# A two-layer network on eight cores: the order of all steps, rearranged

**Profile.** One profiled execution on the slowest core, in us unless ns is written; L12 is line 12 of the kernel. 1 busy time (PEld: TensorE's weight loads), 2 busy tenths in 40 slices (PEclk: granted clock), 3 DMA queues, 4 the chain that ended last, 5 costly groups with the idle time before them and its releaser, 6 DMA issues.

```text
span 201.2 us, 5251 instructions; the slowest of 8 cores (199.5 to 201.2 us)
## 1 busy us (share of the span) xinstructions
PE 189.1 (94%) x1840; PEld 159.7 (79%) x1840; DVE 164.2 (82%) x581; ACT 144.2 (72%) x401; POOL 80.7 (40%) x110
## 2 busy tenths in 40 slices
PE   7858999999999989899998999999999999999991
PEld 6747887899679987667685967877675999999990
DVE  1459999898999679989999889898892598769863
ACT  3366776856797505899769899969999477756752
POOL 3069313592252341620001200743313756958740
PEclk9999999999999999999999999999999999999999
DMA  5898000899914942004000000170405900391000
GB/s 109 176 226 184 2 5 3 95 153 270 203 23 110 192 136 105 0 0 119 3 2 0 3 0 0 28 249 3 156 7 123 297 0 0 54 325 48 3 28 26
DMA packets 11258, 17.43 MB, mean 87 GB/s; under 512 B 1632, under 2 KB 8416, under 8 KB 11232
## 3 DMA queue, kind: packets, MB, share of 16 engines
q1 hardware_dynamic: 11232, 17.10, 35.6%
HBM read 16.27 MB, written 0.82 MB: 85 GB/s over the span
## 4 chain that ended last, share of the span: by engine, by line
PE 66%; DVE 13%; ACT 8%; DMA 4%; POOL 4%; issue 2%; SPq 1%; DVEq 0%; ACTq 0%; POOLq 0%
PE shared L742 6%; PE shared L608 5%; ACT e L1011 5%; PE outs L727 4%; PE shared L610 4%; PE shared L609 4%; PE scores L799 4%; DMA ident_x<-in_ident_x 4%; PE turned L709 4%; PE turned L815 3%; PE outs L834 3%; DVE e L1155 3%; PE scores L685 2%; PE shared L767 2%; DVE e L1167 2%; PE turned L897 2%
## 5 line engine op out<-in xcount | busy, mean ns | idle before, releaser
L1011 ACT ACTIVATE e<-e,neg_max 128x256 f32<-128x256 f32 x64 | 31.6, 505 | 0.0
L974 ACT ACTIVATE pT<-turned 128x512 f32<-128x512 f32 (+1 forms) x48 | 25.9, 592 | 3.5 <-PE turned L815 3.2
L1386 POOL TENSOR_TENSOR h_lo<-pT,h_hi 128x256 fp32r<-128x256 f32 x31 | 22.4, 740 | 7.9 <-ACT h_hi L1056 7.7
L1155 DVE CUSTOM_DVE_ANT_0 e<-scores,bias 128x256 f32<-128x256 f32 x64 | 23.3, 419 | 2.4 <-PE scores L799 2.3
L608 PE MATMUL shared<-xT_hi,w_hi 128*128 128x256 f32 x64 | 20.0, 312 | 2.2 <-ACT kT L957 1.7
L1167 DVE TENSOR_SCALAR e<-e,inv_sum 128x256 f32<-128x256 f32 x64 | 19.9, 353 | 1.1
L799 PE MATMUL scores<-kT,qT 64*128 64x256 f32 x128 | 18.1, 401 | 0.9 <-DVE neg_max L1155 0.9
L1361 POOL TENSOR_TENSOR experts_lo<-raw,experts_hi 128x384 fp32r<-128x384 f32 x9 | 8.8, 1010 | 24.4 <-ACT experts_hi L943 24.4
L609 PE MATMUL shared<-xT_lo,w_hi 128*128 128x256 f32 x64 | 18.0, 282 | 0.0
L610 PE MATMUL shared<-xT_hi,w_lo 128*128 128x256 f32 x64 | 18.0, 281 | 0.0
L1356 POOL TENSOR_TENSOR e<-e,inv_sum 128x320 f32<-128x320 f32 x16 | 11.1, 722 | 16.2 <-DVE inv_sum L1144 16.2
(11 more groups left out here) (219 smaller groups left out, 567.8 us busy)
## 6 DMA issues: line engine op xcount, KB each, us to landing
bias<-line_scratch SPq DMA_DIRECT2D x16, 192.0 KB, 6.2
raw<-in_w_qkv SPq DMA_DIRECT2D x10, 256.0 KB, 7.4
v<-comb_scratch SPq DMA_DIRECT2D x4, 512.0 KB, 6.8
qT<-comb_scratch SPq DMA_DIRECT2D x4, 512.0 KB, 10.1
raw<-in_experts SPq DMA_DIRECT2D x3, 576.0 KB, 3.7
raw<-in_experts SPq DMA_DIRECT2D x2, 768.0 KB, 4.3
w_out<-in_w_out SPq DMA_DIRECT2D x2, 512.0 KB, 4.7
raw<-in_w_qkv SPq DMA_DIRECT2D x4, 128.0 KB, 4.8
```

The lines of the kernel that those rows point to most:

```text
L974: act.activation(pT[0:rows, b, part], turned[0:rows, part], ACT.Copy).then_inc(ready.sem, 1)
L1011: ins = act.activation(part, part, ACT.Exp, bias=neg_max[:, b, c:c + 1], scale=-1.0, accum_out=prob_sum[:, b, c:c + 1])
L1155: dve.tensor_tensor_reduce(e[:, b, c * SEQ:(c + 1) * SEQ], scores[:, par, qt * SEQ:(qt + 1) * SEQ], bias[:, half * HALF + 2 * pair + par, ...
L1386: pool.tensor_tensor(h_lo[:, g % RING, :], h[:, g % 3 * SEQ:(g % 3 + 1) * SEQ], h_hi[:, g % RING, :].bitcast(F32), ALU.subtract).then_inc( ...
```

**Timings so far.**

- time, median of 3 runs: 204.77 us (204.21 to 204.87)
- profiled execution, span of the slowest core: 201.2 us
- spans of the eight cores: 199.5 to 201.2 us
- granted TensorE clock, medians of both dies: 1.000 and 1.000
- busy: TensorE, its weight loads: 189.1 us, 159.7 us
- busy: VectorE, ScalarE, GpSimd: 164.2, 144.2, 80.7 us
- chain that ended last, by engine: TensorE 66%, VectorE 13%, ScalarE 8%, DMA 4%, GpSimd 4%

**Computes.**

```python
def reference(...):
    x = L0_attn_x                                    # 16 sequences x 256 tokens x 128
    # layer 0: windowed attention (windows of 64 tokens plus 16 memory keys), FFN with fp4 quantisation
    x = _layernorm(x + _L0_attn_ref(x, gamma, w_qkv, w_out, pm_k, pm_v), axis=-1)
    x = _layernorm(x + _L0_ffn_ref(x, w_gate, w_up, w_down), axis=-1)
    # layer 1: full attention over 256 tokens with a relative bias, 16 experts (top 8) plus a shared one
    x = _layernorm(x + _L1_attn_ref(x, emb_weight, qkv_w, o_w), axis=-1)
    x = _layernorm(x + _L1_ffn_ref(x, gate_w, expert_bias, w_gate, w_up, w_down, ...), axis=-1)
    return x

def _L0_attn_ref(...):
    h = rmsnorm(x, gamma)
    q, k, v = jnp.split(h @ w_qkv, 3, axis=-1)      # 16 heads of 64, folded into windows of 64
    ...
    k, v = concatenate memory keys and values (16) ahead of the window's 64
    sim = jnp.einsum('bwhid,bwhjd->bwhij', q, k) * scale
    attn = jax.nn.softmax(jnp.where(mask, sim, -jnp.inf), axis=-1)
    out = jnp.einsum('bwhij,bwhjd->bwhid', attn, v)
    ...
    return out @ w_out

def _L0_ffn_ref(x, w_gate, w_up, w_down):           # fp4_linear quantises both operands in blocks of 16
    h = jax.nn.silu(fp4_linear(x, w_gate)) * fp4_linear(x, w_up)
    return fp4_linear(h, w_down)

def _L1_attn_ref(...):
    scores = jnp.einsum('bhqd,bhkd->bhqk', q, k) * scale + bias
    attn = jax.nn.softmax(scores, axis=-1)
    ...
    return a @ o_w.T

def _L1_ffn_ref(...):
    scores = jax.nn.sigmoid(x @ gate_w.T); top 8 of 16 by scores + expert_bias, normalised, times 2.826
    ...
    h = jax.nn.silu(hg) * hu                         # all 16 experts are computed
    y = jnp.einsum('bsed,bse->bsd', ye, combine) + shared expert
    return y
```

**Modification.** Only the table changes. Nearly every step gets another place between 0 and 489; the set of steps, what each does, and the dependences between them stay. The 16 `warm` steps are kept, in other places. The diff is whole:

```diff
--- before.py
+++ after.py
@@ -149,61 +149,61 @@
 
 
 TIMETABLE = {
-    "rms": (0, 7),
-    "scale": (1, 13),
-    "mem": (11, 34),
-    "turn0": (4, 21),
-    "w0": (2, 3, 5, 6, 8, 17, 18, 22),
-    "qk0": (12, 14, 15, 16, 29, 30, 31, 32, 43, 44, 45, 46, 55, 62, 66, 78),
-    "v0": (19, 36, 67, 69, 100, 101, 104, 128),
-    "S0": (20, 27, 41, 51, 61, 70, 102, 108),
-    "E0": (23, 33, 47, 50, 80, 83, 105, 122),
-    "D0": (26, 39, 58, 59, 74, 75, 106, 127),
-    "T0": (38, 49, 63, 68, 85, 91, 123, 132),
-    "V0": (52, 54, 71, 72, 129, 130, 131, 152),
-    "O0": (53, 60, 79, 81, 124, 125, 126, 154),
-    "P0": (76, 77, 148, 157),
-    "norm_attn0": (86, 90, 161, 162),
-    "wq": (28, 35, 37, 40, 42, 48, 56, 64, 65, 73),
-    "wT": (84, 87, 88),
-    "qx": (92, 93, 94, 95, 96, 97, 98, 99, 163, 164, 165, 166, 167, 172, 175, 176),
-    "xq": (103, 187),
-    "gate": (107, 111, 191, 192),
-    "upper": (112, 113, 194, 195),
-    "qh": (114, 117, 120, 134, 136, 138, 140, 142, 143, 144, 116, 119, 121, 135, 137, 139, 141, 145, 146, 147, 196,
-         198, 200, 202, 209, 211, 214, 216, 219, 221, 197, 199, 201, 203, 210, 212, 215, 222, 224, 229),
-    "hT": (151, 153, 230, 237),
-    "down": (155, 239),
-    "warm": (9, 10, 24, 25, 82, 89, 109, 110, 115, 133, 158, 159, 168, 169, 206, 207),
-    "norm_ffn0": (156, 242),
-    "line": (57,),
-    "w1": (118, 149, 150, 181, 182, 204),
-    "turn1": (160, 247),
-    "qk1": (170, 171, 174, 177, 188, 223, 232, 233, 252, 255, 256, 265, 267, 280, 308, 309),
-    "v1": (179, 180, 220, 240, 286, 287, 311, 321),
-    "S1": (173, 178, 184, 193, 225, 236, 243, 251, 259, 263, 271, 282, 292, 301, 316, 326),
-    "E1": (185, 186, 205, 218, 234, 244, 250, 258, 264, 269, 270, 285, 297, 314, 315, 325),
-    "D1": (183, 190, 217, 231, 235, 248, 249, 261, 266, 273, 274, 291, 299, 317, 319, 330),
-    "T1": (189, 213, 226, 238, 241, 254, 257, 268, 281, 290, 295, 310, 313, 322, 327, 331),
-    "V1": (208, 227, 228, 245, 246, 260, 262, 272, 298, 300, 318, 320, 328, 329, 335, 336),
-    "P1": (283, 284, 340, 342),
-    "norm_attn1": (288, 289, 345, 346),
-    "we": (253, 275, 276, 277, 278, 279, 304, 305, 306, 307, 324, 332, 333, 334, 337, 377, 389),
-    "turn2": (294, 353),
-    "gates": (296, 359),
-    "route": (293, 302, 303, 312, 362, 363, 364, 365),
-    "combT": (323, 383),
-    "up": (338, 343, 347, 348, 352, 357, 358, 366, 371, 378, 380, 381, 391, 392, 400, 403, 404, 413, 414, 418, 422,
-         423, 432, 433, 441, 443, 448, 452, 455, 457, 468, 474, 475, 484),
-    "mix": (339, 344, 349, 350, 356, 360, 361, 370, 372, 379, 388, 390, 396, 397, 402, 408, 409, 415, 417, 429, 431,
-         434, 435, 442, 445, 451, 453, 458, 462, 465, 473, 476, 479, 483),
-    "hi": (341, 351, 354, 355, 367, 368, 369, 384, 385, 393, 394, 395, 399, 405, 411, 412, 416, 425, 428, 430, 436,
-         437, 444, 450, 454, 456, 461, 464, 466, 469, 471),
-    "dn": (373, 374, 375, 376, 382, 386, 387, 398, 401, 406, 407, 410, 419, 420, 421, 424, 426, 439, 440, 446, 447,
-         449, 459, 460, 467, 470, 472, 477, 480, 481, 482, 487, 488, 489),
-    "yT": (427, 478),
-    "y": (438, 485),
-    "norm_ffn1": (463, 486),
+        "rms": (1, 10),
+        "scale": (2, 13),
+        "mem": (14, 37),
+        "turn0": (4, 18),
+        "w0": (0, 3, 7, 8, 16, 20, 21, 28),
+        "qk0": (11, 12, 15, 17, 31, 32, 34, 35, 41, 44, 47, 56, 57, 63, 64, 80),
+        "v0": (23, 24, 67, 68, 86, 102, 124, 137),
+        "S0": (19, 29, 43, 51, 65, 71, 100, 107),
+        "E0": (27, 36, 46, 55, 77, 83, 103, 117),
+        "D0": (25, 40, 48, 59, 73, 76, 106, 122),
+        "T0": (39, 49, 62, 69, 88, 98, 131, 145),
+        "V0": (53, 54, 74, 75, 104, 126, 143, 148),
+        "O0": (50, 70, 81, 82, 120, 129, 140, 150),
+        "P0": (78, 79, 146, 156),
+        "norm_attn0": (84, 85, 151, 161),
+        "wq": (26, 30, 38, 42, 45, 52, 58, 60, 61, 72),
+        "wT": (96, 99, 101),
+        "qx": (87, 89, 90, 91, 92, 93, 95, 97, 163, 164, 166, 167, 168, 170, 172, 175),
+        "xq": (105, 183),
+        "gate": (108, 109, 187, 193),
+        "upper": (110, 112, 188, 194),
+        "qh": (113, 115, 119, 123, 127, 130, 133, 135, 136, 138, 114, 118, 121, 125, 128, 132, 134, 139, 142, 144,
+         195, 198, 202, 204, 206, 208, 213, 215, 218, 221, 197, 199, 203, 205, 207, 209, 214, 222, 227, 231),
+        "hT": (147, 149, 230, 236),
+        "down": (153, 239),
+        "warm": (5, 6, 9, 22, 94, 116, 141, 154, 157, 158, 160, 162, 186, 201, 217, 219),
+        "norm_ffn0": (155, 242),
+        "line": (33,),
+        "w1": (66, 111, 152, 184, 189, 191),
+        "turn1": (159, 249),
+        "qk1": (165, 169, 173, 174, 210, 211, 224, 245, 255, 256, 263, 267, 283, 293, 299, 310),
+        "v1": (179, 180, 220, 228, 269, 271, 322, 325),
+        "S1": (171, 177, 182, 192, 225, 235, 241, 250, 261, 272, 278, 287, 297, 304, 313, 319),
+        "E1": (176, 178, 196, 223, 229, 240, 244, 257, 264, 270, 282, 290, 301, 311, 314, 321),
+        "D1": (181, 185, 216, 232, 238, 248, 252, 254, 275, 280, 281, 296, 300, 318, 323, 326),
+        "T1": (190, 212, 226, 237, 243, 253, 262, 268, 279, 289, 294, 305, 312, 324, 329, 332),
+        "V1": (200, 233, 234, 246, 247, 258, 276, 277, 302, 303, 316, 317, 330, 331, 335, 336),
+        "P1": (286, 291, 345, 346),
+        "norm_attn1": (292, 295, 347, 351),
+        "we": (251, 259, 260, 265, 266, 273, 274, 284, 285, 288, 333, 334, 338, 339, 340, 354, 391),
+        "turn2": (298, 357),
+        "gates": (306, 363),
+        "route": (307, 308, 309, 315, 366, 368, 371, 379),
+        "combT": (320, 389),
+        "up": (327, 328, 341, 348, 353, 355, 356, 360, 362, 373, 376, 383, 393, 396, 397, 401, 406, 413, 415, 416,
+         422, 426, 432, 435, 436, 446, 447, 453, 454, 461, 465, 473, 478, 482),
+        "mix": (337, 342, 344, 352, 358, 359, 367, 370, 378, 384, 386, 387, 398, 400, 404, 405, 407, 417, 418, 420,
+         428, 433, 439, 440, 448, 450, 451, 457, 460, 463, 472, 477, 483, 484),
+        "hi": (343, 349, 350, 361, 364, 365, 375, 377, 382, 390, 392, 394, 399, 403, 410, 412, 421, 424, 427, 430,
+         434, 438, 441, 442, 449, 456, 458, 462, 466, 467, 470),
+        "dn": (369, 372, 374, 380, 381, 385, 388, 395, 402, 408, 409, 411, 414, 419, 425, 429, 431, 437, 444, 445,
+         452, 455, 459, 464, 468, 469, 471, 474, 475, 479, 481, 487, 488, 489),
+        "yT": (423, 480),
+        "y": (443, 485),
+        "norm_ffn1": (476, 486),
 }
 
 
```

**Predicted.** TensorE's instruction stream was taken as the bound almost everywhere, with VectorE nearly as full between 80 and 110 us. Gains of 0.4 (start) and 0.7 us (filler), about 1.1 us, gave 203.7 us, range 201.2 to 206.2.

**After the run.** Run time went up by 2.6%.

The changed kernel takes 210.22 us (median; 208.66 to 211.01) against 204.82 us for the kernel before, measured beside it (204.21 to 205.11): 1.026 times, 95% interval 1.0203 to 1.0317. The forecast was 203.7 us.

A forecast was written before the change was run, and what follows sets the result against it.

The forecast's parts named there:

- No work is added or removed and all dependences stay: Whole kernel: the new order can only win idle time or filler time, a few microseconds in all.
- The strongest case for a slower kernel: VectorE or ScalarE meets a late input and everything behind queues; a few 0.5 to 1 us waits give 206.3 us; slower 0.30.
- The bound: TensorE's instruction stream almost everywhere, 10.00 of 10.00 us busy in 160 to 170 us; VectorE nearly as full 80 to 110.
- The start: Kernel's opening: first projection about 1.2 us later, against most of TensorE's 1.72 us wait for ScalarE saved; nets 0 to 0.7 us.
- The products of the identity that nobody reads: Filler between about 46 and 65 us: three steps instead of six, 0.44 us each; up to 1.3 us gain, half counted.
- Nothing between 80 and 110 us: Steps from 80 to 110 us keep VectorE's work, so zero gain was counted there.

**Why the prediction was wrong.**

It forecast 203.7 us with a 30% chance of slower; the changed kernel took 210.22 us against 204.82 us.

**The main cause: TensorE ran out of instructions, because the table also moved 3.6 MB of traffic.** The table gives every step its place in the engines' streams. The step that computes the bias line (the values from which the second layer's attention bias is built) went from place 57 to 33. It takes about 1 us of TensorE and was treated as nothing, but the DMA issuing engine waits for it before it stores the line, loads the six chunks of second-layer weights and gathers the first half of the bias (0.51, 1.54 and 1.54 MB). On the slowest core TensorE computed the line at 21.4 us instead of 32.5, and the DMA engines were full from about 25 to 45 us instead of 35 to 55.

In the kernel before, two blocks of TensorE's instructions (16 KB each, in a DMA queue of their own) moved at 28 and 32 us, ahead of these transfers; in the changed kernel no block moved from 26 to 33.1 us. While the DMA engines were full or had just been, TensorE stood 3.10 us and 2.54 us with nothing in the program to wait for, and after each it ran 3.4 us at half clock, which costs 1.7 us of its work each. Together that is 5.6 + 3.4 = 9.0 us of lost work on that core. A third stretch at half clock, 15.4 to 18.8 us and worth 1.7 us, came before the line was stored and isn't the work of these transfers; what caused it is open. The core took 209.1 us, where it had taken 201.2 before and where the one core without such a standstill now took 199.0. Not all lost work of TensorE lengthens the kernel, and which part does was not separated.

That the early transfers cost the time is shown in both directions: the kernel before with nothing but the line step early took 210.67 us against 203.49 us (1.0286 times); the new order (with one wait of ScalarE taken away, 207.86 us, 1.0207 times) took 203.41 us (0.9983 times) once a single wait on the DMA issuing engine held the transfers back by 18 us. That they do it through TensorE's instructions is read from the traces, and two counts speak strongly for it. In the new order and in the old one with the line early, the first such standstill comes behind the same 334 matmuls and 334 weight loads on every core that has it, though the steps there differ. And on the slowest core of the changed kernel the two standstills come behind 699 and 955 recorded instructions of TensorE, semaphore instructions counted, which are 256 apart.

Point by point:

- *"No work is added or removed and all dependences stay, so an order can only win idle time or filler time."* This is the step that failed. An order also sets when transfers start, and what they collide with. The strongest case for a slower kernel was looked for in queues of ScalarE and VectorE (206.3 us); the line's move was in the diff and its place in the DMA issuing engine's program was there to be read.
- *The bound: TensorE's instruction stream, VectorE between 80 and 110 us.* Right as a reading, and it should have led further. Where TensorE works through some 18 small matmuls each microsecond (176 in 10 us, as many weight loads), the stream itself has to arrive.
- *The start, 0 to 0.7 us of gain, because TensorE's wait of 1.72 us for ScalarE goes.* That wait did go, though the weight copy that had caused it now stands behind three of the four projections and not behind all. In its place the turn of the second sequence, which moved from place 21 to 18, waited 1.67 us for its scaled input on the slowest core (1.28 on the best); VectorE had itself waited until 11.7 us for the second half of x. The first projection came 0.42 us later, not 1.2: the scaled input was ready 1.23 us later, but in the kernel before TensorE was still at its opening products and began the turn 0.77 us after that input was there.
- *The products of the identity that nobody reads, three steps fewer in the chain of waits, 0.7 us of gain.* Not visible. On the one core without standstills, the second layer's first turn began at 71.87 us instead of 71.53, so the start and these products together gained nothing by then. In its first 71.5 us that core ran 10 such matmuls fewer (38 for 48) and as many others (847), but TensorE was idle for 4.2 us instead of 3.2: waiting took the place of the filler.
- *Nothing between 80 and 110 us.* Borne out: on the slowest core the stretch moved by about 10 us and kept its shape (TensorE and VectorE 9.25 and 9.86 us of 10 busy from 90 us on, 9.03 and 9.40 before from 80 us on).

With the transfers held back the new order is 0.9983 times the kernel before (0.9944 to 1.0022): worth nothing that this measurement resolves. The forecast gain of 0.5% lies at the edge of that interval.

The Trainium skill, "Runtime: NRT & Kernel Launch", section "Instruction fetch mechanics", says that the sequencer fetches its instructions by a DMA queue of its own in blocks of 16 KiB (256 instructions), the next while it executes the current one, and that the cost is "mostly hidden". The trace agrees on the block (15 blocks, 0.25 MB in all, and standstills 256 instructions apart) and shows the limit of the rest: no wait marked "issue" on any core of the kernel before from 10 us to the end, up to 4.25 us of it when the DMA engines are 93 to 96% busy. A stretch of 64 matmuls with 64 weight loads in 2.1 us uses up half such a block, by the page's figure an estimate of 4 us for a block. The trace agrees: on the slowest core of the kernel before, two blocks moved 4.0 us apart there. With the line step early in the old order none moved for 5.9 us.

What stays open: whether the block queues behind data in the DMA engines or behind memory traffic, since the records show when a block moves, not when it was asked for; and why core 7 was spared. Its block moved between 28.5 and 31 us beside a DMA share as high (1.30 in this window). Which of the three transfers does most of the harm was not tried.

**What to carry to other kernels.**

In a kernel with a table or a schedule, list what each DMA waits for before judging a reordering; here one step of 1 us that releases 3.6 MB outweighed the new places of all the other steps. An idle time marked "issue" of over a microsecond at the same instruction on several cores, with a DMA share near 1, may be a late instruction block: see whether the instruction queue was silent just before it, and then hold the bulk transfers back from stretches of many small matmuls rather than reorder compute. The mark alone isn't proof. In all four kernels of the new order TensorE also stood up to 1.36 us marked "issue" near 23 us, with the transfers held back too, and where it did, it went on about 0.1 us after VectorE's copy of the keys had ended: that was a wait for VectorE. Cores that differ by 5% under the same program are a hint that the cause isn't in the order of the compute work alone.

**What was not expected of the hardware.**

- On one core no block of TensorE's instructions moved for 5.9 us while 0.96 MB of data did. TensorE resumed 1.3 us after the 1.5 us window in which the block then moved.
- A standstill of 2.5 to 4.3 us was paid again: behind it the granted clock was 0.5 for 3.4 us or, on core 0 of the old order with the line early, for the 5 us from 35.7 us on, where a 128x256 product took 0.41 us instead of 0.28. There the clock fell in the standstill itself: its mean over the 4.4 us from 31.3 to 35.7 us was 0.79, from which 1.8 us at the level of 0.5 is an estimate.
- Not each standstill costs clock. A core of the changed kernel that stood 1.88 and 1.46 us had a mean clock of 0.992, which is one stretch of about 3.4 us at half clock, and one that stood 0.98 and 2.24 us, with ScalarE's early wait for weights removed, had 0.999.
- The second standstill on the slowest core ended at 47.9 us and the clock fell only near 49.5 us, when the DMA engines were idle again and TensorE was busy.
